# Self attention: order of TensorE's work inside a slot, slots of the head transposes, one job for the sums of squares

**Profiler page.** How to read it: one execution, slowest core, us unless ns; L and a number is a source line. 1 busy time by engine, 2 the same in 40 slices (tenths; PEclk the granted TensorE clock), 3 DMA queues, 4 the chain that set the end, 5 groups by cost and what they waited for, 6 DMA issues and landing times.

```text
span 1714.8 us, 23505 instructions
## 1 busy us (share of the span) xinstructions
PE 1535.1 (90%) x6690; PEld 668.9 (39%) x6690; DVE 1016.9 (59%) x1993; ACT 881.2 (51%) x1157; POOL 493.8 (29%) x881
## 2 busy tenths in 40 slices
PE   4599898989899999958989899999998799999999
PEld 2223323232323333323333334333343266676766
DVE  3287777677877778766767677777766220122220
ACT  1177777677777777723546465655665400213121
POOL 5340605060515144234352443625421000000000
PEclk9599999999999999977999899999999999999999
DMA  4422404040404041042334323334230367000000
GB/s 157 107 73 41 106 5 107 5 105 4 106 3 107 5 117 37 26 112 72 97 92 121 91 78 105 108 81 129 55 112 22 113 170 193 17 24 12 24 12 25
DMA packets 100853, 127.61 MB, mean 74 GB/s; under 512 B 10358, under 2 KB 86838, under 8 KB 99478
## 3 DMA queue, kind: packets, MB, share of 16 engines
q1 hardware_dynamic: 96924, 118.68, 25.2%
q10 hardware_dynamic: 3840, 7.87, 1.8%
HBM read 91.46 MB, written 35.05 MB: 74 GB/s over the span
## 4 chain that ended last, share of the span: by engine, by line
PE 68%; DVE 13%; issue 7%; ACT 5%; DMA 2%; POOL 2%; SPq 1%; DVEq 0%; ACTq 0%; POOLq 0%
PE psum L611 10%; PE psum L744 7%; PE psum L928 7%; PE psum L919 6%; PE psum L718 5%; PE psum L730 4%; PE psum L708 4%; DVE SS L1428 4%; PE psum L866 3%; PE psum L582 3%; PE psum L873 3%; DVE mx L1559 3%; PE psum L695 3%; PE psum L594 3%; PE psum L601 3%
## 5 line engine op out<-in xcount | busy, mean ns | idle before, releaser
L1428 DVE SCALAR_TENSOR_TENSOR SS<-psum,cs,G 128x512 f32<-128x512 f32 x512 | 358.0, 744 | 150.7 <-ACT G L960 126.7
L1559 DVE TENSOR_REDUCE mx<-psum 128x1 f32<-128x512 f32 x480 | 312.8, 688 | 141.3 <-PE psum L718 137.8
L1050 ACT ACTIVATE PP<-psum 128x1024 f32<-128x1024 f32 x256 | 257.6, 1023 | 175.8 <-PE psum L730 168.2
L611 PE MATMUL psum<-PP,v 128*64 128x512 f32 x1024 | 282.8, 631 | 4.2 <-ACT PP L966 3.8
L966 ACT ACTIVATE PP<-SS 128x1024 f32<-128x1024 f32 x256 | 269.6, 1053 | 31.9 <-DVE SS L1428 30.9
L960 ACT ACTIVATE G<-psum,cs 128x512 f32<-128x512 f32 x256 | 176.0, 687 | 152.3 <-PE psum L601 140.7
L718 PE MATMUL psum<-heads 96*128 96x512 bf16 x480 | 172.7, 390 | 16.5 <-DVE mx L1559 12.7
L730 PE MATMUL psum<-heads 99*128 99x512 bf16 x508 | 155.6, 389 | 17.2 <-issue 17.0
L744 PE MATMUL psum<-PP,vx 128*32 128x512 f32 x1024 | 140.1, 620 | 4.7 <-ACT PP L1050 4.7
L1125 ACT ACTIVATE heads<-psum 128x512 f32<-128x512 f32 x64 | 38.2, 597 | 160.5 <-PE psum L919 160.5
L718 PEld LDWEIGHTS psum<-heads 96*128 96x128 bf16 x480 | 46.9, 98 | 185.7 <-DVE mx L1559 141.7
(11 more groups left out here) (199 smaller groups left out, 1949.1 us busy)
## 6 DMA issues: line engine op xcount, KB each, us to landing
scr_xk<-part SPq DMA_DIRECT2D x96, 128.0 KB
heads<-scr_xk SPq DMA_DIRECT2D x32, 384.0 KB, 4.2
sq<-scr_n SPq DMA_DIRECT2D x32, 256.0 KB
heads<-scr_q SPq DMA_DIRECT2D x64, 128.0 KB, 4.2
heads<-scr_k SPq DMA_DIRECT2D x64, 128.0 KB, 4.5
v<-in_mask SPq DMA_DIRECT2D x8, 1024.0 KB, 5.1
scr_k<-part SPq DMA_DIRECT2D x48, 128.0 KB
scr_xq<-part SPq DMA_DIRECT2D x48, 128.0 KB
```

Source lines behind the costliest of these rows:

```text
L611: last = nc.tensor.matmul(ACC[64 * half:64 * half + 64], v1[:, par, kb, h], PP[:, kb // 2, 2 * (kb % 2) + half], start=(kb == 0), stop=(kb ...
L1050: nc.scalar.activation(PP[:, kb % 2, 2 * p:2 * p + 2], psum[:, 2 * p:2 * p + 2], ACT.Exp, scale=float(XD) ** -0.5).then_inc(xexp_done, 1)
L1428: vec.scalar_tensor_tensor(SS[:, kb % 2, half], PAIR[kb % 2][half][:], cs[:, half, h:h + 1], G[:, kb % 2], ALU.mult, (ALU.add, ALU.subtrac ...
L1559: vec.tensor_reduce(mx[:, i % NB, 4 * g + i // NB:4 * g + i // NB + 1], MAXB[i % 2], AX.X, ALU.max, negate=True).then_inc(m_done, 1)
```

**Starting point.**

| what | before |
|---|---|
| median of 3 runs | 1716.61 us (1712.75 to 1717.61) |
| profiled execution, own time | 1716.59 us |
| its span, granted TensorE clock | 1714.8 us, 0.958 |
| busy: TensorE, VectorE, ScalarE, GpSimd | 90%, 59%, 51%, 29% of the span |
| self attention, eight batches | 80 to 738 us |
| TensorE busy in 245 to 327 us (one batch) | 75.33 of 82.00 us |
| VectorE, ScalarE busy in the same stretch | 63.04 us, 58.90 us |
| TensorE busy in 738 to 756 us | 7.75 of 18.00 us |
| TensorE busy in 756 to 772 us | 9.78 of 16.00 us |
| TensorE busy in 772 to 800 us | 20.66 of 28.00 us |

**Computes.**

```python
# H = 8 heads, DH = 16; every head has two halves q1, q2 and k1, k2, and v of 32 channels
L1 = einsum('bhnd,bhmd->bhnm', l2norm(q1), l2norm(k1)) * cos_scale   # per head
L2 = einsum('bhnd,bhmd->bhnm', l2norm(q2), l2norm(k2)) * cos_scale
G = tanh(delta_gain * (L1 - L2))
A1, A2 = softmax(L1 + G), softmax(L2 - G)
y = einsum('bhnm,bhmd->bhnd', A1 - lambda_full * A2, v)
y = y * rsqrt(mean(y * y, -1) + RMS_EPS) * subln_weight * (1 - LAMBDA_INIT)
x = x + concat_heads(y) @ Wo.T + bo
# then x = x + cross_attention(layernorm(x), ctx, mask), and x = x + mlp(layernorm(x))
```

**Modification.** In a slot the difference product of the next slot now stands in front of the job and not behind it. Most head transposes move one slot later (those of head 7 of the batch before from slot 2 to 3, of heads 0 to 4 from slots 6, 10, 14, 18, 22 to 7, 11, 15, 19, 23, of head 5 from 26 to 27; head 6 stays at 30), and the other jobs are spread anew. The two jobs for sums of squares (two matmuls each, 64 rows of the bank evacuated each) become one job of four matmuls with one evacuation of 128 rows. In the last batch the jobs ahead for cross attention take other slots, and in the turn to cross attention the third set of queries is read after the first two sets of keys, the output jobs come earlier among the maxima of the second group, and the transposes, the query product and the count that stood behind those maxima now stand between them.

```diff
--- before.py
+++ after.py
@@ -54,16 +54,15 @@
 
 
 SELF_JOBS = (
-    (0, "ss", 0), (1, "ss", 1), (2, "head", 7), (4, "v", 0), (6, "head", 0), (8, "v", 1), (10, "head", 1),
-    (14, "head", 2), (15, "yT", 0), (16, "yT", 1), (18, "head", 3), (19, "o", 0), (20, "o", 1), (21, "xT", 0),
-    (22, "head", 4), (23, "xT", 1), (25, "q", 0), (26, "head", 5), (27, "q", 1), (28, "k", 0), (29, "k", 1),
-    (30, "head", 6))
+    (1, "ss", 0), (2, "v", 0), (3, "head", 7), (6, "v", 1), (7, "head", 0), (11, "head", 1), (13, "yT", 0), (14, "yT", 1),
+    (15, "head", 2), (17, "o", 0), (18, "o", 1), (19, "head", 3), (21, "xT", 0), (22, "xT", 1), (23, "head", 4),
+    (25, "q", 0), (26, "q", 1), (27, "head", 5), (28, "k", 0), (29, "k", 1), (30, "head", 6))
 SELF_AHEAD = (
-    (0, "xT", 0), (1, "xT", 1), (2, "q", 0), (3, "q", 1), (4, "k", 0), (5, "k", 1), (6, "ss", 0), (7, "ss", 1),
-    (8, "v", 0), (9, "v", 1))
+    (0, "xT", 0), (1, "xT", 1), (2, "q", 0), (3, "q", 1), (4, "k", 0), (5, "k", 1), (6, "ss", 0), (8, "v", 0),
+    (9, "v", 1))
 SELF_LAST = (
-    (2, "head", 7), (6, "head", 0), (10, "head", 1), (12, "yT", 0), (13, "yT", 1), (15, "head", 2), (18, "head", 3),
-    (20, "o", 0), (22, "o", 1), (24, "head", 4), (27, "head", 5), (30, "head", 6))
+    (3, "head", 7), (7, "head", 0), (11, "head", 1), (13, "yT", 0), (14, "yT", 1), (16, "head", 2), (19, "head", 3),
+    (21, "o", 0), (23, "o", 1), (25, "head", 4), (27, "head", 5), (30, "head", 6))
 AFTER_NEXT, NEXT = {"xT", "q", "k"}, {"ss", "v"}
 BEFORE = {("head", 7), ("yT", 0), ("yT", 1), ("o", 0), ("o", 1)}
 
@@ -73,11 +72,12 @@
 
 
     def __init__(self, listed, used, keep=lambda kind, n: True, banks=2):
-        self.slot, self.of, self.used = {}, {}, list(used)
+        self.slot, self.of, self.used, self.each_bank = {}, {}, list(used), [0, 0]
         for i, (slot, kind, n) in enumerate(listed):
             if keep(kind, n):
                 k = i % banks
                 self.used[k] = self.used[k] + 1
+                self.each_bank[k] += 1
                 self.of[kind, n] = self.slot[slot] = (kind, n, k, self.used[k])
 
     def each(self, kinds):
@@ -96,7 +96,7 @@
     ("k", 0, 0), ("k", 1, 0), ("v", 0, 0), ("v", 1, 0), ("count", 0, -1), ("xT", 0, 0), ("xT", 1, 0), ("q", 0, 0),
     ("q", 1, 0), ("k", 0, 1), ("mxT", -1, 0), ("xT", 0, 1), ("xT", 1, 1), ("q", 0, 1), ("count", 0, 0))
 
-AHEAD_SLOTS = {1: 0, 3: 1, 5: 2, 7: 3, 11: 4, 17: 5, 19: 6, 21: 7, 23: 8, 28: 9}
+AHEAD_SLOTS = {0: 0, 2: 1, 6: 2, 8: 3, 12: 4, 15: 5, 17: 6, 18: 7, 20: 8, 28: 9}
 CROSS_BEHIND = (("group", 3), ("yT", 0), ("yT", 1), ("o", 0), ("o", 1))
 
 
@@ -142,10 +142,10 @@
     ahead = Jobs(SELF_AHEAD, (0, 0))
     second = Jobs(SELF_AHEAD, ahead.used, lambda kind, n: kind in AFTER_NEXT)
     first = Jobs(SELF_JOBS, second.used, lambda kind, n: (kind, n) not in BEFORE)
-    each = len(SELF_JOBS) // 2
+    each = Jobs(SELF_JOBS, (0, 0)).each_bank
 
     def middle(b):
-        return Jobs(SELF_JOBS, [u + (b - 1) * each for u in first.used])
+        return Jobs(SELF_JOBS, [u + (b - 1) * n for u, n in zip(first.used, each)])
 
     sixth = Jobs(SELF_JOBS, middle(B - 3).used, lambda kind, n: kind not in AFTER_NEXT)
     last = Jobs(SELF_LAST, sixth.used, banks=1)
@@ -344,7 +344,7 @@
 
             def spread_norms(n, jobs):
 
-                k, count = jobs.of["ss", 1][2:]
+                k, count = jobs.of["ss", 0][2:]
                 sp.wait_ge(job_read[k], 1 + count)
                 for j in range(4):
                     sp.dma_start(scr_n[0, H * j:H * j + H], norm[32 * j:32 * j + H]).then_inc(norm_written, 16)
@@ -497,17 +497,17 @@
             read_queries(0)
             read_queries(1)
             write_parts(0, 1)
+            sp.wait_ge(xheads_ready, 2 * 48)
+            sp.wait_ge(l_ps, 2 * B * TILES)
+            read_keys(0)
+            sp.wait_ge(mask_read, 1)
+            load_mask(1)
+            sp.wait_ge(xheads_ready, 2 * 48 + 16)
+            read_keys(1)
+            sp.dma_start(kx[XK:XK + 3], scr_one).then_inc(ones_loaded, 16)
+            sp.wait_ge(xheads_ready, 2 * 48 + 32)
             sp.wait_ge(xscr_written[1], 144)
             read_queries(2)
-            sp.wait_ge(xheads_ready, 3 * 48)
-            sp.wait_ge(l_ps, 2 * B * TILES)
-            read_keys(0)
-            sp.dma_start(kx[XK:XK + 3], scr_one).then_inc(ones_loaded, 16)
-            sp.wait_ge(mask_read, 1)
-            load_mask(1)
-            sp.wait_ge(xheads_ready, 3 * 48 + 16)
-            read_keys(1)
-            sp.wait_ge(xheads_ready, 3 * 48 + 32)
             read_keys(2)
             shift_rows(0, 0, in_ahead("mxT", -1, 0))
             cross_transfers(0, cross_first(), True, True)
@@ -564,7 +564,7 @@
                 elif kind == "q" and i == 0:
                     made("xT", 1)
                 elif kind == "ss":
-                    pe.wait_ge(sq_ready, at(n, 4, 2 * i + 2))
+                    pe.wait_ge(sq_ready, at(n, 4, 4))
                 elif kind == "head":
                     pe.wait_ge(acc_ready, 1 + at(n, H, i + 1))
                 elif kind == "yT" and i == 0:
@@ -581,7 +581,7 @@
                     for c in range(KC):
                         last = nc.tensor.matmul(o, w[:, c, i * P:(i + 1) * P], xnT[:, c], start=(c == 0), stop=(c == KC - 1))
                 elif kind == "ss":
-                    for j in (2 * i, 2 * i + 1):
+                    for j in range(4):
                         last = nc.tensor.matmul(o[32 * j:32 * j + 32], gather16, sq[:, j], start=True, stop=True)
                 elif kind == "head":
                     for t in range(NB):
@@ -627,11 +627,6 @@
                         self_values(T, b, par, t - LAG)
                     elif t < LAG and before:
                         self_values(T - TILES, b - 1, 1 - par, TILES + t - LAG)
-                    if t in jobs.slot:
-                        job = jobs.slot[t]
-                        self_job(job, jobs, *job_sequence(job, b, par))
-                    if others and t in others:
-                        cross_job(*CROSS_AHEAD[others[t]], others[t])
                     if not before and t + 1 == TILES // 2:
                         pe.wait_ge(heads_ready[1], 128)
                     if t + 1 < TILES:
@@ -640,6 +635,11 @@
                         for c in range(KC):
                             pe.wait_ge(heads_ready[c], at(b, 128, 256))
                         difference(T + TILES, 1 - par, 0)
+                    if t in jobs.slot:
+                        job = jobs.slot[t]
+                        self_job(job, jobs, *job_sequence(job, b, par))
+                    if others and t in others:
+                        cross_job(*CROSS_AHEAD[others[t]], others[t])
 
                     if kb == LAG:
                         self_values(T, b, par, t - LAG)
@@ -809,26 +809,28 @@
                 pe.wait_ge(s_done, 2 * FREE + 2 * B * TILES)
                 if masked:
                     pe.wait_ge(mnext_ready, 1)
-                pe.wait_ge(xheads_ready, 3 * 48 + 16)
+                pe.wait_ge(xheads_ready, 2 * 48 + 16)
                 for i in range(16):
                     first_max_tile(0, i, masked)
                     if i == 3:
                         behind_job("head", 7)
                 ahead_job("mxT", -1, 0)
-                pe.wait_ge(xheads_ready, 3 * 48 + 32)
+                pe.wait_ge(xheads_ready, 2 * 48 + 32)
                 for i in range(16):
                     first_max_tile(1, i, masked)
-                    if i == 5:
+                    if i == 1:
                         behind_job("yT", 0)
                         behind_job("yT", 1)
-                    elif i == 8:
+                    elif i == 3:
                         behind_job("o", 0)
+                    elif i == 5:
+                        behind_job("o", 1)
+                    elif i == 7:
+                        ahead_job("xT", 0, 1)
+                        ahead_job("xT", 1, 1)
                     elif i == 11:
-                        behind_job("o", 1)
-                ahead_job("xT", 0, 1)
-                ahead_job("xT", 1, 1)
-                ahead_job("q", 0, 1)
-                ahead_job("count", 0, 0)
+                        ahead_job("q", 0, 1)
+                        ahead_job("count", 0, 0)
                 pe.wait_ge(m_done, FREE + 32)
                 pe.wait_ge(ones_loaded, 16)
                 pe.wait_ge(shift_ready, 16)
@@ -1438,10 +1440,9 @@
 
                     vec.tensor_scalar(raw[:, j], JOB[k], -FLT_MAX, FLT_MAX, ALU.max, ALU.min).then_inc(job_read[k], 1)
                 elif kind == "ss":
-                    r = slice(64 * i, 64 * i + 64)
-                    if i == 0 and (not isinstance(n, int) or n):
+                    if not isinstance(n, int) or n:
                         dve.wait_ge(norm_written, at(n, 64, 0))
-                    vec.tensor_scalar(norm[r], JOB[k][r], COS_EPS ** 2, HAT ** -2, ALU.max, ALU.mult
```

(15 more changed lines are left out.)

**Predicted.** The prediction took TensorE to set the pace in self attention. Stalls 17 us, sums of squares 8 and the turn to cross attention 10 made 35 us off 1716.6, so 1682 us, range 1664 to 1703.

**Effect.** New time over old: 0.9769, so faster.

| | before | after |
|---|---|---|
| median | 1714.86 us (4 runs, 1712.75 to 1717.61) | 1676.04 us (4 runs, 1671.63 to 1677.82) |
| ratio, 95% interval | | 0.9769 [0.9743, 0.9795] |
| span of the profiled execution, clock | 1714.8 us, 0.958 | 1669.8 us, 0.967 |
| self attention, first to last score product | 80.02 to 737.77: 657.8 us | 78.36 to 705.88: 627.5 us |
| turn, to the first score product of cross attention (L730) | to 795.61: 57.8 us | to 751.52: 45.6 us |

The kernel is about 39 us faster. The profiled execution of after is the fastest of its four, so the stages differ by a little more than the medians. Of its 45 us, 30 lie in self attention and 12 in the turn; 1.7 lie ahead of self attention and 0.8 behind the turn.

The account below looks back on a forecast made before the run.

Parts of the forecast that it names:

- What bounds the kernel there: Self attention: TensorE sets the pace; about 5 us of a batch is idle TensorE, nearly all before the head transposes.
- 4.6 us of stalls a batch become about 2.5: Self attention: transposes one slot later stop waiting for ScalarE's accumulator copy; 2.1 us x 8 = 17 us off.
- The sums of squares: Self attention: two jobs of about 1.0 us each become one costing what one did; 0.95 us x 8 = 8 us off.
- The turn: Turn to cross attention: first keys land some 5 us sooner, transposes and query product between maxima save about 5 more.
- The other side: Self attention: transposes lose the shadow of copy and tanh, 64 x 0.6 = 38 us, giving 1747 us; chance of slower 0.05.
- the term of 17 us: Self attention: fewer TensorE stalls from moved transposes and the difference product ahead of the job, 2.1 us x 8.

**Why the prediction was right on the time, and wrong on the stalls.**

The prediction was 1682 us (1664 to 1703) against 1714.9 measured before; the kernel took 1676.0 us, ratio 0.9769 [0.9743, 0.9795].

- **What bounds the kernel there: TensorE, right.** It is 90% busy before and after, and its busy time fell by 32 us (1535.1 to 1502.9) while the span fell by 45.
- **The main cause.** TensorE sets the pace, and it got through the same products in less time: with shorter steps between them in self attention (10 to 12 us), one job for sums of squares in place of two (8 to 9 us), fewer waits through the moved slots (10 us, most of it idle time), and keys that come sooner at the turn (12 us). Self attention became shorter by 30 of the 45 us of the traced spans, 657.8 to 627.5 us. TensorE's idle time in it fell by only 4.4 us (53.6 to 49.2), its busy time by 25.9 (604.2 to 578.3). Four parts of similar size were measured by kernels of their own: putting the job back in front of the difference product cost 10 to 12 us, splitting the sums of squares again cost 8 to 9 us, moving only the slots on the kernel before gained 10 us (self attention lost 7.5 us of idle time in its trace), and putting back the turn to cross attention with the jobs ahead of it cost 12 to 13 us. The four add up to about 42 us where the medians show 39; the intervals of the ratios leave 3 to 8 us on each, and the parts act on each other.
- **A part that nobody forecast: the clock.** TensorE was at the lower of its two clock levels for 24.5 us of self attention before and for 11.1 after, an estimated 7 us at most of the 30. This is not sure to be the change's doing. The kernels with the turn put back, alone and with the jobs ahead, have the same self attention up to its last batch, and were there for 21.9 and 27.8 us; their self attention took 631.5 and 632.5 us. Beside them the trace of the changed kernel flatters it by 4 to 5 us. All six stretches at the lower level that began inside self attention before, and the one after, began within 2 us of the end of a TensorE wait of 1.1 to 1.8 us; other waits of that length were followed by none.
- **"4.6 us of stalls a batch become about 2.5": this step was wrong.** The prediction took about 5 us of a batch as idle, nearly all of it the transposes' wait for the accumulator's copy; in the six middle batches 7.1 us a batch were idle, 4.6 of them that wait. It let the wait disappear and kept 0.85 us each at two heads, since a job in the slot of the copy was to fill the others. The wait did disappear (27.8 us in six batches, then none), but behind the copy stands tanh on the same engine, and the difference product in front of the job now waited 26.1 us for it in 480 us, 4.3 us a batch. TensorE's idle time in the eight batches was 53.6 us before and 49.2 after: 4 us less, not 17 (7.5 us less in the six middle ones, where the same step gives 12.6). At those two heads 0.9 and 1.7 us stayed, and 0.4 to 0.5 us each at heads 2 and 4, although a job stood in the slot of their copy. Slot 10 shows it: it was 3.11 us with the transposes in it, and is 3.56 us with nothing in it but a wait.
- **What stood in its place: shorter steps, unseen by the prediction.** It read the difference product as 0.32 us wherever it stands. In front of a 64-row score product it takes 0.31 to 0.32 us to the next start; in front of a job with a full 128 x 128 weight tile it takes 0.22. Slots with a product as job went from 3.46 to 3.37 us, with transposes of x from 2.14 to 2.09; with the order undone they were 3.46 and 2.13. That is 1.2 us a batch, 10 us in eight, and agrees with the 10 to 12 us that putting the job back in front cost and with the 9.4 us of its self attention. Moving the slots alone gained 10 us by another way: its idle time fell by 7.5 us. The new order and the single job for sums of squares gave some of that back as waits, 46.1 us of idle time with the slots alone and 49.2 with all of it.
- **The sums of squares: right.** Forecast 8 us; splitting them again cost 8 to 9 us, and slot 0 went between 1.65 and 2.64 us. The price was taken from a row of the same shape elsewhere in the trace (1.06 us for four products on separate column groups), and the one job took 1.07.
- **The turn: right in size, its cause only in part.** Forecast 10 us, 5 for keys that come sooner and 5 for transposes and a query product among the maxima; the trace has 12.2, with 8.1 up to the first maximum and 4.1 behind it. The first keys do go out just behind the last score product. But with the third queries put back in front of them they still did, 0.5 us behind it: the query products for cross attention had moved three slots earlier, so that the last parts were written 12 us ahead of the end of self attention (693.9 against 705.9 us) and not 3 us (734.7 against 737.8). With those slots put back as well, the keys started 7.6 us late again and TensorE stood 7.9 us for them. The prediction had named the order of the reads, which with the new slots is worth about 1 us. Whether the order would have been enough with the old slots was not measured.
- **The other side,** transposes that lose the shadow of copy and tanh, 38 us: with the transposes left in their old slots and only the order changed, TensorE waited 42.8 us for tanh where it had waited 27.3 for the copy. All its idle time in self attention grew by 9 us, and the kernel was still 9 us faster. With the transposes moved as well, 26.1 us of the wait for tanh remained.

So the sum came out near the measured time in part by luck: the term of 17 us stood for stalls that shrank by 4, in a place where a cause of similar size, the order's shorter steps, had been priced at nothing.

On the step, the Trainium skill, "TensorE: Matmul & The Clock Gate", section "Step-by-step: what each phase is for", says that weight loads are pulled ahead of running matmuls where the row groups don't conflict or the background weight buffer is their target. The trace agrees for the full tile: in the changed kernel the load of a job's weights began at 469.42 us, together with the difference product, and the job at 469.64. In the kernel before the load of the score products began at 421.63, together with their own product and 0.32 us after the difference product's start. That the pulled load is what shortens the step is argued from these starts; no kernel took the load away alone.

**What to carry to other kernels.**

Before counting a removed wait as gained, go one dependency further: what stands behind the thing waited for on the same engine (here tanh behind the copy), and who waits for that once the first waiter is moved away. Price an instruction from rows with the same successor as in the new order, since the start-to-start step depends on what follows it. When a transfer starts too late, look both at when its data are made and at the order of the queue, and measure each without the other. Here, with the reads in their old order, the queries' earlier slots brought the first maximum 6.7 us forward (12.0 to 5.3 us behind the last score product), and the new order of the reads 1.1 us on top. And before a shorter busy time is called less work, compare the granted clock of the two traces over the same stage.

**What the hardware showed that was not expected.**

- The same fp16 product of 128 x 128 against 512 columns took 0.22 us to the next start when a full-tile product followed and 0.31 to 0.32 when score products (64 rows) or the sums of squares (32 columns) followed; the job took 1.82 us to the next start in both orders, with one step of 0.53 us among three of 0.43, the first in the old order and the last in the new. The sums of squares saw no gain from the difference product in front of them: 398.97 to 399.29 us.
- VectorE's addition into Y, 0.29 us in the median of its 64, took 1.77 us once in the changed kernel, while GpSimd multiplied Y: it began inside that multiplication and ended 0.14 us behind it. The next logits, exponentials and value products were late with it.

```profile
419.55 1.91 POOL L1213 TENSOR_TENSOR Y<-Y,rms 128x1024 f32<-128x1024 f32 x1
419.83 1.77 DVE L1463 TENSOR_TENSOR Y<-t 128x128 f32<-128x128 f32 x1
```

The Trainium skill, "SBUF — State Buffer", section "Who interferes with whom", says that a VectorE instruction with two SBUF inputs contends with a GpSimd instruction that reads SBUF; these two rows agree, and no kernel here tried it alone.
